# Causal masks by VectorE instead of identity matmuls, in a fused attention and mixture-of-experts kernel

**Trace summary.** One profiled execution on the slowest core, in us unless ns is written; L12 is line 12 of the kernel. 1 busy time (PEld: TensorE's weight loads), 2 busy tenths in 40 slices (PEclk: granted clock), 3 DMA queues, 4 the chain that ended last, 5 costly groups with the idle time before them and its releaser, 6 DMA issues.

```text
span 3594.5 us, 65681 instructions; the slowest of 8 cores (3564.1 to 3594.5 us)
## 1 busy us (share of the span) xinstructions
PE 3021.6 (84%) x23484; PEld 1932.9 (54%) x23484; DVE 1216.4 (34%) x1911; ACT 1111.8 (31%) x1730; POOL 427.4 (12%) x467
## 2 busy tenths in 40 slices
PE   3489999999999999930379999999999999999970
PEld 2343444443434333220368778867787777787750
DVE  6175555556555656431111111111111111111113
ACT  3115544544454445650012212211122212221110
POOL 1000000000000000003000000222322223322212
PEclk7699999999999999955689999999999999999985
DMA  8999998999999998785999999946873937700129
GB/s 220 146 147 142 111 119 112 121 109 125 118 121 109 121 118 106 101 283 136 200 341 332 331 335 294 177 74 208 301 266 126 304 103 278 236 20 21 29 82 303
DMA packets 143401, 622.45 MB, mean 173 GB/s; under 512 B 37002, under 2 KB 53898, under 8 KB 100016
## 3 DMA queue, kind: packets, MB, share of 16 engines
q0 software_dynamic: 61040, 348.70, 54.3%
q1 hardware_dynamic: 76160, 257.50, 22.1%
q10 hardware_dynamic: 5904, 12.06, 1.5%
HBM read 892.36 MB, written 223.36 MB: 310 GB/s over the span
## 4 chain that ended last, share of the span: by engine, by line
PE 77%; DMA 9%; DVE 6%; issue 4%; ACT 1%; SPq 1%; POOL 1%; another core or an unknown queue 0%; DVEq 0%; ACTq 0%; POOLq 0%
PE psB L675 18%; PE psA L661 17%; PE psC L699 9%; PE acc L591 7%; PE ring L566 5%; PE ring L544 4%; DVE pm L773 4%; PE ring L516 3%; PE ring L524 3%; PE ring L533 3%; PE ring L572 3%; DMA scr_w<-wtab 2%; DMA out<-xo 2%; DMA xst<-x_seq 1%; PE ring L577 1%
## 5 line engine op out<-in xcount | busy, mean ns | idle before, releaser
L773 DVE TENSOR_REDUCE pm<-ring 128x1 f32<-128x1024 f32 (+3 forms) x640 | 669.8, 1061 | 375.5 <-PE ring L544 237.8
L1022 ACT ACTIVATE pT<-ring 128x1024 bf16<-128x1024 f32 (+3 forms) x640 | 572.3, 896 | 464.4 <-PE ring L572 260.1
L661 PE MATMUL psA<-xT,wbuf 128*128 128x256 bf16 x5888 | 651.2, 273 | 59.2 <-DMA wbuf<-scr_w 43.3
L675 PE MATMUL psB<-z_sb,wbuf 128*128 128x256 bf16 x5888 | 656.3, 273 | 0.2 <-ACT s_sb L1074 0.2
L661 PEld LDWEIGHTS psA<-xT,wbuf 128*128 128x128 bf16 x5888 | 575.5, 98 | 136.0 <-issue 63.9
L675 PEld LDWEIGHTS psB<-z_sb,wbuf 128*128 128x128 bf16 x5888 | 575.4, 98 | 67.4 <-issue 0.5
L1067 ACT ACTIVATE x2t<-psA,bias 128x256 bf16<-128x256 f32 x368 | 173.4, 475 | 955.7 <-PE psA L661 924.2
L469 POOL DMA_INDIRECT wbuf<-scr_w,idxw x300 | 297.0, 990 | 782.3 <-PE psB L675 287.0
L947 DVE SCALAR_TENSOR_TENSOR z_sb<-psA,bias,x2t 128x256 bf16<-128x256 f32 x368 | 176.9, 483 | 525.7 <-PE psA L661 467.4
L699 PE MATMUL psC<-wbuf,s_sb 128*128 128x512 bf16 x1472 | 336.7, 382 | 7.6 <-DMA wbuf<-wtab 7.6
L591 PE MATMUL acc<-pT,vS 128*128 128x512 bf16 (+3 forms) x1280 | 341.5, 351 | 0.5 <-issue 0.4
(11 more groups left out here) (133 smaller groups left out, 1789.1 us busy)
## 6 DMA issues: line engine op xcount, KB each, us to landing
scr_w<-wtab POOLq DMA_DIRECT2D x35, 4096.0 KB, 39.6
wbuf<-scr_w SPq DMA_DIRECT2D x140, 1024.0 KB, 22.5
scr_y<-y_sb SPq DMA_DIRECT2D x92, 256.0 KB
wbuf<-wtab POOLq DMA_DIRECT2D x20, 1024.0 KB
xst<-x_seq SPq DMA_DIRECT2D x32, 512.0 KB, 7.2
scr_xd<-zero_sb ACTq DMA_DIRECT2D x1, 11776.0 KB, 274.3
xrow<-scr_xd SPq DMA_DIRECT2D x23, 512.0 KB
scr_att<-att SPq DMA_DIRECT2D x32, 256.0 KB, 20.1
```

Source lines behind the costliest of these rows:

```text
L661: ins = t.matmul(ps[j][:, 0:TB], wb[:, o:o + 128], x[:, hc * TB:(hc + 1) * TB], start=(hc == 0), stop=(hc == HC - 1))
L675: ins = t.matmul(psB[j][:, 0:TB], wbuf[8 + gc // 2][:, o:o + 128], z_sb[:, f * TB:(f + 1) * TB], start=(f == 0), stop=(f == FC - 1))
L773: v.tensor_reduce(p4[:, a % 4, h, b:b + 1], ps[:, :].rearrange("p (r f) -> p r f", r=2)[:, :, 0:w], AX.XY, ALU.max).then_inc(sm["v_m"], 1)
L1022: a.activation(pT[(n - 1) % NPB][:, :].rearrange("p (r f) -> p r f", r=2)[:, :, c0:512], ps[:, :].rearrange("p (r f) -> p r f", r=2)[:, :, ...
```

**Old kernel.**

| | us |
|---|---|
| time, median of 3 runs (range) | 3613.72 (3604.07 to 3624.55) |
| the profiled execution: its own time | 3596.06 |
| its span (slowest core, core 1) | 3594.5 |
| PE busy | 3021.6 (84%) |
| DVE busy | 1216.4 (34%) |
| ACT busy | 1111.8 (31%) |
| first K projection starts | 141.20 |
| last of the first 33 casts issued; one takes about 39.6 | 1470.85 |
| last P of attention on the chain that ended last | 1537.86 |
| GpSimd starts to scatter rows to the experts | 1640.73 |

**Reference program.**

```python
x = L0_attn_x                                   # (4, 4096, 1024) float32
x = x + attn(layernorm(x), qkv_weights)         # 16 heads of 64, causal
x = x + moe(layernorm(x), ...)                  # 8 experts, top 2, DFF 2048
# attn
a = einsum('aib,ajb->aij', q, k) / sqrt(64)
a = tril * a + -1e9 * (1 - tril)
heads = einsum('aij,ajb->aib', softmax(a), v)
# one expert
z = (x @ w1 + b1) * (x @ w2 + b2)
y = silu(z @ wg + bg) @ w3 + b3
```

**Patch.**

1. Max pass: the mask matmuls go. VectorE adds the mask (0 or -1e9) to the diagonal 128 columns of both score halves in PSUM, waits for its own result, and then reduces.
2. Key pass: the mask matmuls go. The exponential is taken of unmasked scores, and VectorE then clamps the diagonal 128 columns of each half to 3e38 and multiplies them by a mask of 1 or 0, in SBUF. The diagonal P waits for that. In VectorE's order this stands two S places behind its S.
3. The float32 identity that kind X uses is loaded with the constants at the start, not behind the first stage; its place in SBUF is moved out of the memory that the first stage uses.
4. The load of each block's rows for the experts is issued by ACT's queue, not by SP's.
5. The residual's loads are awaited four tiles at a time (4 semaphores, not 16).

```diff
@@ sync_program
+            q.dma_start(out=ident_f[:, :], in_=din["ident_f"]).then_inc(sm["q_const"], 16)
...
             q.wait_ge(sm["v_xT"], NT_SEQ)
-            q.dma_start(out=ident_f[:, :], in_=din["ident_f"]).then_inc(sm["q_const"], 16)
...
-                q.dma_start(out=x2[:, i * D:(i + 1) * D], in_=din["x_seq"][2 * i]).then_inc(xo_sem[i], 16)
-                q.dma_start(out=atl[i][:, :], in_=scr["att"][i]).then_inc(xo_sem[i], 16)
+                q.dma_start(out=x2[:, i * D:(i + 1) * D], in_=din["x_seq"][2 * i]).then_inc(xo_sem[i // 4], 16)
+                q.dma_start(out=atl[i][:, :], in_=scr["att"][i]).then_inc(xo_sem[i // 4], 16)
...
-            load_rows(0)
...
-                if b + 1 < NBLK:
-                    q.wait_ge(sm["p_xt"], NTT * (b + 1))
-                    load_rows(b + 1)
@@ tensor_program
-            t.wait_ge(sm["q_const"], 32)
+            t.wait_ge(sm["q_const"], 48)
...
-            t.wait_ge(sm["q_const"], 48)
...
                 elif kind == "M":
...
-                                       stop=not diag, tile_position=(r, 0))
-                    if diag:
-                        for k in range(2):
-                            ins = t.matmul(ps[:, k * 512 + w - 128:k * 512 + w], ident_bf, mask_max[k],
-                                           start=False, stop=True)
+                                       stop=True, tile_position=(r, 0))
...
                 elif kind == "S":
...
-                                       stop=not diag, tile_position=(r, 0))
-                    if diag:
-                        for k in range(2):
-                            ins = t.matmul(ps[:, k * 512 + c0:k * 512 + c0 + 128], ident_bf, mask_key[k],
-                                           start=False, stop=True)
+                                       stop=True, tile_position=(r, 0))
...
                 elif kind == "P":
...
-                    t.wait_ge(sm["a_p"], n + 1)
+                    if b >= 4 * a:
+                        count["diag"] += 1
+                        t.wait_ge(sm["v_pm"], count["diag"])
+                    else:
+                        t.wait_ge(sm["a_p"], n + 1)
@@ vector_program
+            masked = []
+
+            def mask_keys(upto):
+
+                while masked and masked[0][0] <= upto:
+                    u, c0 = masked.pop(0)
+                    v.wait_ge(sm["a_p"], u)
+                    p3 = pT[(u - 1) % NPB][:, :].rearrange("p (r f) -> p r f", r=2)[:, :, c0:c0 + 128]
+                    v.scalar_tensor_tensor(p3, p3, 3.0e38, mask_key.rearrange("p (r f) -> p r f", r=2),
+                                           ALU.min, ALU.mult).then_inc(sm["v_pm"], 1)
+
             for kind, hp, a, h, b, slot, before in ORDER:
...
-                if kind == "V":
+                if kind == "S":
+                    if b >= 4 * a:
+                        masked.append((done["S"], 128 * (b - 4 * a)))
+                    mask_keys(done["S"] - 2)
+                elif kind == "P":
+                    mask_keys(done["P"])
+                elif kind == "V":
...
                     v.wait_ge(sm["p_m"], done["M"])
+                    if b == a // 4:
+                        last = ps[:, :].rearrange("p (r f) -> p r f", r=2)[:, :, w - 128:w]
+                        step(v.tensor_tensor(last, last, mask_max.rearrange("p (r f) -> p r f", r=2), ALU.add))
+                        settle()
                     v.tensor_reduce(p4[:, a % 4, h, b:b + 1],
...
             def residual(i4):
+                v.wait_ge(xo_sem[i4], 8 * 16)
                 for i in range(4 * i4, 4 * i4 + 4):
-                    v.wait_ge(xo_sem[i], 32)
@@ scalar_program
+            def load_rows(b):
+                a.dma_start(out=xrow[:, :].rearrange("p (t d) -> p t d", t=NTT),
+                            in_=scr["xd"][b * TB:(b + 1) * TB, :].rearrange("(t p) d -> p t d", p=128)
+                            ).then_inc(sm["q_xr"], 16)
+
             a.wait_ge(sm["v_idx"], 1)
+            a.wait_ge(sm["g_xd"], 32 * 16)
+            a.wait_ge(sm["q_x2d"], 16 * NT)
+            load_rows(0)
...
+                    if f == 1 and b + 1 < NBLK:
+                        a.wait_ge(sm["p_xt"], NTT * (b + 1))
+                        load_rows(b + 1)
@@ kernel (host)
-            cbf[:, 5 + r] = np.where(kpos[r][:, None] <= qpos[None, :], 0.0, NEG)
+            cbf[:, 5 + r] = kpos[r][:, None] <= qpos[None, :]
```

More of the change, by code:

```diff
@@ L115 @@
     "p_k", "a_k0", "a_k", "p_q", "a_q", "p_v", "v_v", "p_m", "v_m", "v_nm", "p_t", "v_t",
-    "p_s", "a_p", "p_pv", "a_oc", "p_x", "v_x",
+    "p_s", "a_p", "p_pv", "a_oc", "p_x", "v_x", "v_pm",
     "q_x2d", "q_zero", "v_lg", "v_top", "a_sig", "v_oh", "p_rank", "v_idx",
     "g_xd", "q_xr", "p_xt", "v_xT2", "p_g", "g_cast",
-    "p_a2", "p_a", "a_x2", "v_z", "p_b", "a_s", "p_c", "v_y", "v_out", "q_out",
+    "p_a2", "p_a", "a_x2", "v_z", "p_b", "a_s", "p_c", "v_y", "v_out",
 )
@@ L160, in build_program @@
         att_sem = [ctx.enter_context(nc.semaphore(f"q_att{j}")) for j in range(4)]
-        xo_sem = [ctx.enter_context(nc.semaphore(f"q_xo{j}")) for j in range(NT)]
+        xo_sem = [ctx.enter_context(nc.semaphore(f"q_xo{j}")) for j in range(NT // 4)]
         w_sem = [ctx.enter_context(nc.semaphore(f"g_w{c}")) for c in range(NCH)]
@@ L174, in build_program @@
         tri_sb, ident_bf, sel = (cbf[:, k * 128:(k + 1) * 128] for k in range(3))
-        mask_max = [cbf[:, 384 + k * 128:512 + k * 128] for k in range(2)]
-        mask_key = [cbf[:, 640 + k * 128:768 + k * 128] for k in range(2)]
+        mask_max = cbf[:, 384:640]
+        mask_key = cbf[:, 640:896]
         ones_sb = sb("ones_sb", [128, 128], BF16)
@@ L197, in build_program @@
         wv_sl = asb("wv_sl", [128, 2 * D], BF16)
+        ident_f = asb("identf_sb", [128, 128], F32)
         zero_sb = asb("zero_sb", [128, D], BF16)
@@ L206, in build_program @@
             psTR = [lctx.enter_context(nc.psum_tensor(f"psTR{j}", [128, 1024], BF16)) for j in range(4)]
-        ident_f = asb("identf_sb", [128, 128], F32)
         kT = [asb(f"kT{j}", [128, S], BF16) for j in range(4)]
@@ L337, in sync_program @@
             q.wait_ge(sm["q_x2d"], 16 * NT)
[L339 to L342, removed]
             def load_biases(e):
@@ L537, in tensor_program @@
                 elif kind == "M":
-                    diag = b == a // 4
                     w = 128 * min(4, a + 1 - 4 * b)
@@ L560, in tensor_program @@
                     c0 = 128 * max(0, b - 4 * a)
-                    diag = b >= 4 * a
                     t.wait_ge(sm["a_k"], 16 * (hp // 2 + 1))
```

**Outcome.** Slower: a run takes 3.3% more time than it did.

The changed kernel is slower: 3738.36 us (median of 4 runs) against 3619.14 us for the kernel before (4 runs), ratio 1.0327, 95% interval 1.0255 to 1.0399. One execution of each was a slow one, with the cores of one die at a lower clock; ratios and stage lengths here leave such executions or cores out.

The account below looks back on a forecast made before the run. The prediction took PE to set the pace in attention, busy 186.07 of 200 us. Its terms, -82 - 39 + 45 + 16 = -60 us, gave about 3554 us, range 3505 to 3602 us.

Parts of the forecast that it names:

- PE's mask matmuls are worth 82 us, on the path.: Attention, 256 diagonal tiles: removing mask matmuls saves PE 0.12 us each in key pass, 0.2 in max pass, 82 us.
- 45 of VectorE's 225 us reach PE.: Attention: VectorE's added mask additions and multiplications take 225 us, of which 45 us land on PE's path.
- The strongest way to the other side: 169 us reach PE, 3678 us: Attention: VectorE becomes the pace, three quarters of its 225 us reach PE, giving 3678 us; chance of slower 0.07.
- The identity's early load gives 39 us.: Start of attention: the first K matmul's 39.1 us wait for the identity goes, all on the path, about 39 us.
- 16 us for the grouped residual waits and the loads under the casts.: Behind attention: awaiting residual rows four at a time costs about 6 us, loads during serial weight casts about 10 us.
- The rows' move to ACT's queue is nothing.: Experts: issuing the rows' loads from ACT's queue was taken to change the time by nothing.

**Why the prediction was wrong.**

Forecast were 3554 us and a faster kernel; measured were 3738.36 us, 3.3% slower than before.

The main cause, shown by runs: with VectorE putting on both causal masks the attention stage takes 1521.7 us, with both masks on PE and all else as changed 1398.7 us. Those 123 us are the whole loss (119 us between the medians). They are made of three parts. Taking the mask matmuls off PE, with no mask at all, shortens the stage by 32 us. VectorE's two extra operations (one for each diagonal tile of either pass), done on scratch with no other engine waiting, lengthen it by 64 us. That they stand in PE's path (the addition keeps a PSUM ring slot from the next scores, the product with V waits for its mask behind all else that VectorE has in its order) lengthens it by another 90 us. On core 1 this last part is 62 us more of PE idling, of which the product's wait for its mask makes 58.4 us, and 31 us more of PE being busy, at a mean granted clock of 0.95 instead of 0.98. Each length is from one execution, with cores that differ by up to 11 us, so the parts are good to some us.

Point by point:

- "PE's mask matmuls are worth 82 us, on the path." The size was right, the path was not. PE's busy time in the stage fell by 81.0 us on core 1, but 48 us of it came back as idle time, mostly waits for a ring slot that a max reduction held. PE was busy 92% of the stage, and I took that as the bound. But of PE's waits 54.3 us were for slots held by reductions with the masks on PE, and 89.1 us with no masks: part of the time the ring of three PSUM buffers and VectorE set the pace already. So 32 us came where 82 were put.
- "45 of VectorE's 225 us reach PE." This is the step that failed. The work itself was sized nearly right: 243 us by the operations' durations and the waits between them, about 213 us with their overlap. But 64 us of occupancy and 90 us of dependencies reached PE, 154 us where 45 were put. I reasoned from the mean, VectorE at about 80% of the stage and so not the bound. In the changed kernel VectorE was busy only 978.6 of 1524.8 us (64%) and still kept PE waiting. One of the longest waits, 3.11 us, shows how: in the key pass the last four tiles of a group of four query tiles are all diagonal, and there an addition (0.42 us), a reduction (1.22 us), the five small steps for the maximum, and three masks (1.09 us) stood one behind the other while the product waited. On core 1 each of the 15 waits of over 1.5 us for a mask ends right behind a group's maximum steps, and they make 34.9 of the 58.4 us. Whether another order of VectorE's work would take them away was not tried.
- "The strongest way to the other side: 169 us reach PE, 3678 us", at a chance of 7% for slower. The outcome was on that side and beyond that size, but not by that mechanism alone: VectorE never became the pace over the stage, it held PE up at single places. Each half does it alone: the max pass's mask on VectorE costs 48 us of the stage, the key pass's 62 us, each net of what PE saves.
- The clock was missing from the sum. It was at its 2.4 GHz level throughout the stage before (mean 1.00). In the changed kernel it fell to the 1.2 GHz level behind a wait of 3.11 us; a score pair then took 0.60 us instead of 0.39, and the mean over the stage was 0.95. With the same 8,192 matmuls PE was busy 1260.1 us in the changed kernel and 1211.2 us with no masks at all, whose clock was 0.99. The ratio of the two clocks accounts for these 49 us (an estimate: 1211.2 x 0.99 / 0.95 = 1262 us). The Trainium skill, "TensorE: Matmul & The Clock Gate", section "What's actually happening", says that the throttled state is the default and activity releases it; the trace agrees, with the 0.60 us pair right behind a wait of 3.11 us.
- "The identity's early load gives 39 us." The wait is gone, but 39.1 us was core 1's; the median core had waited 32.1 us. Attention began 28 us earlier with both masks back on PE and 20 us earlier in the changed kernel, so the first stage itself ended later in both, by about 3 and 11 us, for a cause left open. Of the 28 us the end of the kernel kept 5: behind attention 37.4 us of waiting for weight pieces stood in the experts where 7.6 us had been (core 1).
- "16 us for the grouped residual waits and the loads under the casts." It was 3 us in the changed kernel and 5 us with both masks on PE. On core 1 the last of the first 33 casts was issued at 1468.56 us in the changed kernel and took some 40 us, and attention ended at 1650 us, so the loads never met the casts.
- "The rows' move to ACT's queue is nothing." Not settled: a wait of 18.5 us for rows went, and waits for weights of 37 to 45 us came where 7.6 us had been (core 1). In the changed kernel the first product with w3 followed the routing 17 us sooner, and what came behind it took 30 us more, a loss of 13 us that the sum put at nothing. No run moved the rows' loads alone.

Put together, in medians over the cores: 32 us gained by PE's shorter work where 82 were forecast, 154 us lost by VectorE's where 45 were, 20 us gained at the start where 39 were, 3 us lost in residual and routing where 16 were, and 13 us lost in the experts where none were, which makes 118 us; the median core's span grew by 119 us.

On core 1 the stage's sum closes as well. From both masks on PE to both on VectorE the stage on core 1 grew by 123.2 us: PE's busy time fell by 32.0 us (81 us of work gone, 49 us added at the lower clock) and its idle time rose by 155.2 us. PE's waits for the ring slots of the reduction rose from 54.3 to 149.4 us (all lines together), and the waits of the product for its mask from none to 58.4 us: 153.5 us of the 155.2.

**What to carry to other kernels.**

Don't price work moved to a half-idle in-order engine by its mean load: ask what else stands before it in that engine's order at the moment when the busy engine needs the result, and whether such moments come in bunches, as diagonal tiles do. Two cheap kernels tell the halves apart before the change is built: one without the moved work at all gives the most that can be gained (here 32 us of stage, against 81 us of busy time), and one with the work on scratch gives what occupancy alone costs (here 64 us). Here a pair of mask matmuls cost TensorE 81 / 512 = 0.16 us of busy time on average, and the VectorE operation in its place 0.42 us and another wait: a poor trade in this kernel.

**What the runs showed of the hardware that was not expected.**

The multiplication of bfloat16 tiles in SBUF (128x256, `scalar_tensor_tensor`) took 417 ns, practically as long as the float32 addition of the same shape in PSUM (`tensor_tensor`, 429 ns). The same addition on SBUF scratch took 416 ns, so PSUM made it 3% longer; whether the type matters can't be read from this, since the operation differs too. Three multiplications in a row took 1.09 us, 0.36 us each.

Waits of no more than 3.1 us, spread through a stage in which PE was busy 83% of the time, went with a mean granted clock of 0.95 where it had been 1.00. Against the kernel without masks, with the same matmuls at 0.99, PE was busy 49 us longer.
